# When the last units' matrices are added up, and four unused products in a wait of TensorE

## The diff under test

`LATE = 4` takes the fourth unit's product (v = 3) out of the form in which the next unit's adding up stands inside the product: there both halves of the product now run first, and then come the adding up of unit 4, the turning back of the first half, the turning of unit 4 and the turning back of the second half. ScalarE's order follows. For v = 0, 1 and 2 nothing changes, and v = 4 goes to the last unit's procedure as before. Besides, at the end of block 3, ahead of the last block's `add_block`, TensorE waits for the last but one of that block's eight sums and does four matmuls of 128x512 whose result in `acc[:, 0, :]` nobody reads; the last block's first product overwrites it.

```diff
--- before.py
+++ after.py
@@ -15,6 +15,7 @@
 R = 4
 H = P // 2
 V = 6
+LATE = 4
 BANK = 512
 BIG = 4
 RING = 5
@@ -465,6 +466,13 @@
                     mm = nc.tensor.transpose(acc[:, q, t * P:(t + 1) * P], yT[:, t * P:(t + 1) * P], ident[:, :])
                 mm.then_inc(y_turned, 1)
 
+            def keep_warm(n):
+
+                pe.wait_ge(summed, (n + 2) * NF - 1)
+                pe.wait_ge(banks_free, banks_of(n) + 1)
+                for k in range(4):
+                    nc.tensor.matmul(acc[:, 0, :], xT[:, k, 0:P], xT[:, k, 0:BANK], start=True, stop=True)
+
 
             def add_w(v):
 
@@ -543,6 +551,8 @@
 
                     add_wgt(n + 1)
                     block_back(n, Q - 1)
+                    if n + 2 == BLOCKS:
+                        keep_warm(n)
                     add_block(n + 1)
                     turn_block(n + 1)
                 else:
@@ -555,7 +565,7 @@
                 for b in range(PAIRS):
                     pe.wait_ge(banks_free, BANKS + (v - 2) * PAIRS + b + 1)
                     for k in range(KT):
-                        if v + 2 < V and b and k == KT // 2:
+                        if v + 1 < LATE and b and k == KT // 2:
 
                             add_w(v + 1)
                             turn_back(v, 0)
@@ -564,7 +574,12 @@
                             mm = nc.tensor.matmul(acc[h * H:(h + 1) * H, bank(v, b), :], unit_WT(v)[:, k, :],
                                                   xT[:, k, at:at + BANK], start=(k == 0), stop=(k == KT - 1))
                     mm.then_inc(bank_done, 1)
-                if v + 2 < V:
+                if v + 1 < LATE:
+                    turn_w(v + 1)
+                    turn_back(v, 1)
+                elif v + 2 < V:
+                    add_w(v + 1)
+                    turn_back(v, 0)
                     turn_w(v + 1)
                     turn_back(v, 1)
                 else:
@@ -692,9 +707,13 @@
 
             for v in range(V - 1):
                 take_product(v, 0)
-                if v + 2 < V:
+                if v + 1 < LATE:
                     take_folded(v + 1)
                     take_product(v, 1)
+                    take_w(v + 1)
+                elif v + 2 < V:
+                    take_product(v, 1)
+                    take_folded(v + 1)
                     take_w(v + 1)
                 else:
                     take_product(v, 1)
```

## The computation

```python
# x (32, 64, 1024) f32; wq (32, 1024, 1024) int32; weight (1024, 1024) f32; scale, wscale, bscale, zp (32,)
dW = einsum('i,ijk->jk', scale * wscale, wq.astype(f32)) + dot(scale, zp.astype(f32))
W = weight + dW
db = einsum('i,ij->j', scale * bscale, bq.astype(f32)) + dot(scale, zp.astype(f32))
b = bias + db
out = x + einsum('bsi,oi->bso', x, W) + b
```

## Where the time went without the edit

| | |
|---|---|
| time, median of 3 runs | 380.46 us (378.92 to 381.48) |
| profiled execution: its time, its span | 378.9 us, 377.1 us |
| busy: TensorE, VectorE, ScalarE | 315.8 us (84%), 286.3 us (76%), 78.1 us (21%) |
| mean granted TensorE clock | 0.922 of full |
| data moved | 155.55 MB, mean 412 GB/s over the span |
| unit 4's matrix: TensorE's turning of it, ScalarE's copy of that | 0.66 us from 338.84, 0.63 us from 339.54 |
| last unit's adding up on TensorE | 1.93 us from 354.17, 32 matmuls |
| chain that ended last | DMA 56%, VectorE 28%, TensorE 12% |

### One profiled run, no edit

How to read it: one execution, slowest core, us unless ns; L and a number is a source line. 1 busy time by engine, 2 the same in 40 slices (tenths; PEclk the granted TensorE clock), 3 DMA queues, 4 the chain that set the end, 5 groups by cost and what they waited for, 6 DMA issues and landing times.

```text
span 377.1 us, 3369 instructions
## 1 busy us (share of the span) xinstructions
PE 315.8 (84%) x1396; PEld 148.8 (39%) x1396; DVE 286.3 (76%) x111; ACT 78.1 (21%) x114; POOL 29.9 (8%) x30
## 2 busy tenths in 40 slices
PE   0980195599969995999869995999999999969996
PEld 0870191144414442444334441444433233323463
DVE  1004999598969799797969899999998989799401
ACT  1681000301122111302130121211212132112211
POOL 1000000004000300020000311100202020200000
PEclk9996555699989999899989996999999999999999
DMA  8999999999999999999999999999999999999993
GB/s 335 425 421 435 426 429 429 422 429 430 426 429 423 432 425 425 428 428 426 433 422 426 428 422 422 418 424 421 417 422 422 423 417 422 421 421 419 415 372 90
DMA packets 18602, 155.55 MB, mean 412 GB/s; under 512 B 1754, under 2 KB 3930, under 8 KB 6619
## 3 DMA queue, kind: packets, MB, share of 16 engines
q1 hardware_dynamic: 18288, 154.67, 97.9%
q10 hardware_dynamic: 298, 0.66, 0.4%
HBM read 146.94 MB, written 8.39 MB: 412 GB/s over the span
## 4 chain that ended last, share of the span: by engine, by line
DMA 56%; DVE 28%; PE 12%; issue 1%; POOL 1%; SPq 1%; ACT 0%; DVEq 0%; ACTq 0%
DMA ring<-_itok_Bx4096x_dram 53%; DVE y L359 14%; DVE ring L376 12%; PE acc L564 5%; PE acc L593 4%; DMA ring<-in_L_cond_weight_dram 3%; PE turn L448 2%; DVE y L354 1%; PE acc L491 1%; PE turn L508 0%; POOL ring L297 0%; SPq L239 0%; POOL ring L303 0%; SPq L245 0%; PE acc L580 0%
## 5 line engine op out<-in xcount | busy, mean ns | idle before, releaser
L359 DVE SCALAR_TENSOR_TENSOR y<-ring,coef_f,y 128x4096 f32<-128x4096 int32 x35 | 157.0, 4485 | 18.9 <-DMA ring<-_itok_Bx4096x_dram 18.4
L537 PE MATMUL acc<-xT,WT 128*128 128x512 f32 x320 | 140.3, 594 | 2.9 <-ACT WT L636 2.9
L376 DVE SCALAR_TENSOR_TENSOR ring<-ring,coef_f 128x2048 f32<-128x2048 int32 x47 | 110.6, 2355 | 9.1 <-DMA ring<-_itok_Bx4096x_dram 4.4
L537 PEld LDWEIGHTS acc<-xT,WT 128*128 128x128 f32 x320 | 59.6, 190 | 74.4 <-issue 74.4
L564 PE MATMUL acc<-xT,wgt 128*64 128x512 f32 x192 | 42.3, 595 | 0.0
L644 ACT ACTIVATE yT<-acc,b_col 128x512 f32<-128x512 f32 x20 | 13.7, 687 | 127.2 <-PE acc L465 95.4
L448 PE MATMUL turn<-y,fold 128*32 128x512 f32 x80 | 15.7, 926 | 22.9 <-DVE y L359 22.9
L354 DVE TENSOR_SCALAR y<-ring,coef_f 128x4096 f32<-128x4096 int32 x5 | 11.8, 2353 | 27.0 <-DMA ring<-_itok_Bx4096x_dram 14.5
L295 POOL TENSOR_TENSOR wgt<-wgt,ident 128x128 f32<-128x128 f32 x5 | 14.7, 2936 | 193.9 <-DMA wgt<-in_L_cond_weight_dram 193.9
L564 PE MATMUL acc<-xT,WT 128*64 128x512 f32 x128 | 28.3, 595 | 0.0
L412 PE MATMUL turn<-ident,y 128*128 128x128 f32 x128 | 17.2, 291 | 10.5 <-DMA y<-in_x_dram 9.6
(11 more groups left out here) (69 smaller groups left out, 154.8 us busy)
## 6 DMA issues: line engine op xcount, KB each, us to landing
ring<-_itok_Bx4096x_dram SPq DMA_DIRECT2D x40, 2048.0 KB, 15.4
ring<-_itok_Bx4096x_dram SPq DMA_DIRECT2D x48, 1024.0 KB, 10.0
y<-in_x_dram SPq DMA_DIRECT2D x4, 2048.0 KB, 15.4
out_dram<-y SPq DMA_DIRECT2D x1, 7168.0 KB, 25.9
wgt<-in_L_cond_weight_dram SPq DMA_DIRECT2D x4, 512.0 KB, 15.7
ring<-in_L_cond_weight_dram SPq DMA_DIRECT2D x6, 256.0 KB, 10.0
out_dram<-y SPq DMA_DIRECT2D x4, 256.0 KB, 2.4
wgt<-in_L_cond_weight_dram ACTq DMA_DIRECT2D x1, 512.0 KB, 12.2
```

The source lines that it names most:

```text
L359: nc.vector.scalar_tensor_tensor(out=block_W, in0=parted(big_tile(t)), scalar=coef_f[:, i:i + 1], in1=block_W, op0=ALU.mult, op1=ALU.add). ...
L376: nc.vector.scalar_tensor_tensor(out=part, in0=small_tile(s), scalar=coef_f[:, i:i + 1], in1=part if i else stage[:, :], op0=ALU.mult, op1 ...
L537: mm = nc.tensor.matmul(acc[:, q, :], block_WT()[:, k, :], xT[:, k, q * BANK:(q + 1) * BANK], start=(k == 0), stop=(k == KT - 1))
```

## Expected

Bounds taken: tile loads pacing VectorE, then TensorE's chain after a unit's matrix is summed. About 2.8 us from the new order plus under 0.5 us from unused products gave 380.46 - 2.9 = 377.5 us, range 375.4 to 379.8.

## Timing with the edit

Change in run time: -1.2%.

| | before | after |
|---|---|---|
| time, median (lowest to highest) | 380.72 us (378.92 to 381.60), 6 runs | 376.07 us (375.92 to 376.34), 6 runs |
| profiled execution: its time, its span | 378.9 us, 377.1 us | 376.25 us, 374.4 us |
| TensorE busy, mean granted clock | 315.8 us, 0.922 | 318.0 us, 0.926 |

The ratio is 0.9881, 95% interval [0.9858, 0.9905]: 1.2% faster. The medians differ by 4.65 us. Two things in the table matter for the reading. The two profiled spans differ by only 2.7 us. And the runs of the kernel before scatter over 2.7 us, with the profiled one the fastest of them, while those of the changed kernel lie within 0.42 us.

A forecast was written before the change was run, and what follows sets the result against it.

The forecast's parts named there:

- The fifth product starts at 337.0 to 337.4 us instead of 340.29: Fifth unit's adding up: 3.65 us of held-back product fill a 2.98 us wait; fifth product starts 2.9 to 3.3 us earlier.
- VectorE's last multiplications then cut the gain: Last unit's adding up: behind VectorE's multiplications ending at 352.59, it ends at 353.1 to 353.3; about 2.8 us stays.
- The four unused products keep the clock: Ahead of last block's adding up: they fill a 4.19 us wait; later products about 2 us earlier, under 0.5 us survives.
- Slower, at 381.5 us or more, if the new waits dropped the clock: Split waits around fifth unit's adding up: clock at 0.50 gives 381.5 us, longer 385; slower by over 1% chance 0.05.
- The sum, 380.46 - 2.9 = 377.5 us: Whole kernel: a start of 380.46 us less a gain of 2.9 us gives 377.5 us.
- the three outcomes: Whole kernel's time: chances of faster by over 1% 0.22, within 1% 0.73, slower by over 1% 0.05.

## Afterwards

### Why the prediction was right, and which term it lacked

The main cause of the measured outcome is the new order around the fifth unit's adding up. Alone, without the unused products, it took 376.15 us against 380.58, the whole gain. It works in two ways. It fills TensorE's 2.98 us wait for VectorE with product work that used to stand behind that wait: 2.7 us, by the traces. And TensorE no longer falls to half its clock behind that wait, as it does in the one trace of a common run of the kernel before: 1.65 us between the medians, by a kernel in the old order whose wait was filled with two unused products (378.86 against 380.51 us), and 1.6 us between the spans of two traces of the kernel before, one with the fall and one without (378.7 and 377.1 us). Together that is 4.35 of the 4.65 us measured; the 0.3 us left are smaller than the uncertainty of the second term (0.4 to 1.9 us by the interval of the ratio). The runs bear out the first term: the 9 of 40 runs of the kernel before that took 378.8 to 379.1 us lie 2.7 to 3.0 us above the changed kernel's 376.07.

Point by point, as the prediction put it:

- *The fifth product starts at 337.0 to 337.4 us instead of 340.29, because 3.65 us of held-back product fill a wait of 2.98 us and a round trip through ScalarE becomes exposed.* Right: it started at 337.02, with 0.22 and 0.28 us of new waits for ScalarE.
- *VectorE's last multiplications then cut the gain, and the last unit's adding up ends at 353.1 to 353.3 instead of 356.1, so that about 2.8 us stay.* Right in mechanism, and in size to 0.1 us: 353.40, 2.70 us, and the rest of the chain moved whole. VectorE's end hardly moved (352.59 and 352.71); the adding up needed 0.69 us behind it, not the 0.48 of a quarter of 1.93.
- *The four unused products keep the clock, start later products about 2 us earlier, and almost nothing of it survives, since the fourth unit waits for VectorE anyway.* Right: the granted clock from 230 to 235 us rose from 0.50 to 1.00, the last block's first product came 1.90 us sooner, and the products alone took 380.85 us, ratio 1.0005. That the lead only lengthens the next wait was foreseen; that the clock can then fall behind that wait was not: in the old order it grew from 2.98 to 4.78 us, and the clock in the 5 us from 335 us was 0.74 instead of 1.00.
- *Slower, at 381.5 us or more, if the new waits dropped the clock.* It did not happen: the waits after are 1.29, 0.22 and 0.28 us, and the clock from 330 to 350 us is 1.00.
- *The sum, 380.46 - 2.9 = 377.5 us.* This step failed, by 1.4 us. It took the median of the runs of before as its start and the durations of a profiled execution that was itself 1.5 us faster than that median (378.92). What the typical run loses and the profiled one does not was left standing in the sum, as if it lay where the change does not act. In fact it lay in the very wait that the change fills. The missing term measured 1.65 us. By the profiled execution's own time the same terms give 378.9 - 2.9 = 376.0 us, against 376.07 measured (376.25 for the profiled execution after). The range of 375.4 to 379.8 held the result with 0.7 us to spare. That is in part luck, since nothing in the prediction made the kernel faster by a clock kept behind this wait. The likeliest of the three outcomes was put at within 1% (0.73), and it was 1.2% faster (0.22).

That the common runs lose it by the clock, and not late data, is shown by a second trace of the unchanged kernel, from a run of 380.47 us. Its wait ended at 333.69 us, as in the faster run (333.67), but behind it the granted clock was 0.50, the lower of the two levels (1.2 and 2.4 GHz), and the next product started 1.60 us later. The trace also shows what differed ahead of it: TensorE reached that wait 0.55 us sooner and stood for 3.53 us instead of 2.98. It was sooner since the last block's adding up had lost less to the clock (3.04 us for its 16 matmuls, not 3.64). A loss in one place thus shortened the wait in the next. Whether the shorter wait is also what spared the clock there is not shown: there is one trace of each outcome, and the moment of the wait differs as well as its length.

The page "TensorE: Matmul & The Clock Gate" of the Trainium skill, section "What's actually happening", says that the array's clock is throttled by default, that activity releases it, and that the hardware's look at activity is free-running, so that a transition's place varies from run to run. The traces here agree as to the outcome: the same program showed 1.00 and 0.50 behind the same wait. As the two waits differ in length, they do not show which part of the difference lies in the place alone.

What stays open: some runs of the kernel before lie in a third group, near 381.5 us, of which there is no trace. One run in 12 of the kernel with four filling products lay there too (381.69 us), and one in 12 with the unused products of the change alone (381.66 us). Whether a longer low stretch makes it was not tried.

### What to carry to other kernels

Before a sum of durations is taken from a trace, hold the profiled execution's time against the median: if the two differ by an amount that counts beside the effect sought (here 1.5 us beside 2.9), ask which wait could have gone the other way, and start the sum from the time that belongs to the trace. Where TensorE waits in the middle of work that does not need what it waits for, put that work first: here it filled the wait and kept the clock as well. Unused products are worth only what the next wait for another engine leaves of their lead, and they must end before the data come: four of them in the fourth unit's wait held up what followed by 1.25 us, and two did not.

### What the runs showed of the hardware

- The same wait had two outcomes in one program. The kernel before was timed 40 times beside the experiments: 9 runs took 378.8 to 379.1 us, the other 31 took 380.2 to 381.9. A wait of 2.98 us kept the clock at 1.00 in one trace, one of 3.53 us was followed by 0.50 in another, and, with the unused products alone, one of 4.78 us by 0.74 on average over 335 to 340 us. No run shows a limit between them.
- The clock need not fall inside the wait. In the second trace of the kernel before TensorE went back to work at 333.69 us; the clock was still 1.00 up to 334.5, and 0.53 from there to 335. Ahead of the last block it was the same (1.00 from 231 to 232 us, 0.57 in the next, work from 231.47), while in the first trace it was down before the work began (0.50 from 230 to 231 us, work from 231.39).
- The mean clock of the whole span does not tell the two outcomes apart: it was 0.922 in the faster trace of the kernel before and 0.928 in the slower.
- Where unused products stand decides what they do. Four ahead of the last block gave 12 of 12 runs at 380.45 us or more (before, in the same series: 21 of 23 at 380.19 or more). Two in the wait that mattered gave 12 of 12 at 379.71 us or less (before, in the same series: 7 of 17).
- An f32 product of 128x128 by 512 columns was recorded as two matmuls and cost 0.9 us at full clock (four took 3.67 us).
